# The last two experts of a decoder layer: the second half of their tokens in two parts of 128 columns

### What does this kernel compute?

```python
def _moe(x, rw, rb, w1, b1, w2, b2):            # D=128, FF=512, E=8, K=2, T=1024 tokens
    router_weights = jax.nn.softmax(xf @ rw + rb, axis=-1)
    topw, topi = jax.lax.top_k(router_weights, K)
    topw = jax.nn.softmax(topw, axis=-1)
    combine = jnp.zeros((T, E), xf.dtype).at[jnp.arange(T)[:, None], topi].add(topw)
    h = jax.nn.gelu(jnp.einsum('td,edf->etf', xf, w1) + b1[:, None, :], approximate=False)
    eo = jnp.einsum('etf,efd->etd', h, w2) + b2[:, None, :]
    out = jnp.einsum('etd,te->td', eo, combine)
...
x = _layernorm(x + _moe(x, ...), ln3_g, ln3_b)   # (x - mean) / sqrt(var + 1e-05) * g + b
```

### What was edited?

The second half of the last two experts' tokens is cut in two: the parts are now 256, 128 and 128 columns. Each of the two experts gets three downward products in place of two, and the last normalisation gets three parts in place of two, the last two of one tile of 128 tokens each, with their own statistics, root and store. The three transposed sums lie in three PSUM banks that the upward products have left. In VectorE's program the first part's `finish` now stands ahead of the last part's statistics.

```diff
-    JOBS = [(g, 0, CH) for g in range(STEPS - 2)] + [(STEPS - 2 + i % 2, i // 2 * HALF, HALF) for i in range(4)]
+    LAST = ((0, HALF), (HALF, P), (HALF + P, P))
+    JOBS = [(g, 0, CH) for g in range(STEPS - 2)] + [(STEPS - 2 + i, first, w) for first, w in LAST for i in range(2)]
...
-        PARTS = [(c * TPC, TPC) for c in range(CHUNKS - 1)] + [(TILES - TPC, TPC // 2), (TILES - TPC // 2, TPC // 2)]
-        LATE = len(PARTS) - 1
+        PARTS = [(c * TPC, TPC) for c in range(CHUNKS - 1)] + [(TILES - TPC + first // P, w // P) for first, w in LAST]
...
-            return act_ps if p < LATE - 1 else scores_ps[:, 0, p - LATE + 1, :]
+            return act_ps if p == 0 else scores_ps[:, (p - 1) // 2, (p - 1) % 2, :]
...
-                pe.wait_ge(acc_ready, (E, STEPS, STEPS + 2)[p])
+                pe.wait_ge(acc_ready, (E, STEPS, STEPS + 2, STEPS + 4)[p])
...
             down(STEPS)
             transpose_sum(1)
             down(STEPS + 1)
+            down(STEPS + 2)
             transpose_sum(2)
+            down(STEPS + 3)
+            transpose_sum(3)
...
-                if p < LATE - 1:
+                if p == 0:
...
             z1 = statistics(1)
             add_expert(STEPS + 1)
             centered = [center(1, z1)]
+            add_expert(STEPS + 2)
             z2 = statistics(2)
             centered.append(center(2, z2))
+            add_expert(STEPS + 3)
             finish(1, centered[0])
+            z3 = statistics(3)
+            centered.append(center(3, z3))
             finish(2, centered[1])
+            finish(3, centered[2])
```

More of the change, by code:

```diff
@@ L205, in build_decoder_layer @@
         l3chain, ve3_ready, rstd3_ready, y_ready, stored = (
-            sem("l3chain"), sem("ve3_ready"), sem("rstd3_ready"), [sem(f"y_ready{p}") for p in range(CHUNKS + 1)], sem("stored"))
+            sem("l3chain"), sem("ve3_ready"), sem("rstd3_ready"), [sem(f"y_ready{p}") for p in range(CHUNKS + len(LAST) - 1)], sem("stored"))
         chain_g = sem("chain_g")
```

### What does the profiler show before the change?

One profiled execution on the slowest core, in us unless ns is written; L12 is line 12 of the kernel. 1 busy time (PEld: TensorE's weight loads), 2 busy tenths in 40 slices (PEclk: granted clock), 3 DMA queues, 4 the chain that ended last, 5 costly groups with the idle time before them and its releaser, 6 DMA issues.

```text
span 185.8 us, 4770 instructions
## 1 busy us (share of the span) xinstructions
PE 174.4 (94%) x1742; PEld 128.4 (69%) x1742; DVE 158.3 (85%) x306; ACT 136.4 (73%) x243; POOL 95.3 (51%) x140
## 2 busy tenths in 40 slices
PE   6999799999999999998999999999999999999860
PEld 2467466657667656766788888887888888888750
DVE  4487788877998999997999799989988998777784
ACT  3347757878888768869997888879887889888600
POOL 7469999886699468876569999100000200000011
PEclk9999999999999999999999999999999999999998
DMA  4637402116115200221000591000048110000001
GB/s 112 189 55 177 127 4 64 30 30 185 25 44 153 58 4 0 60 63 54 5 0 13 178 288 38 0 0 0 0 120 276 64 45 14 4 0 0 0 0 56
DMA packets 15270, 11.77 MB, mean 63 GB/s; under 512 B 2904, under 2 KB 11904, under 8 KB 15248
## 3 DMA queue, kind: packets, MB, share of 16 engines
q1 hardware_dynamic: 14688, 11.28, 21.3%
q10 hardware_dynamic: 560, 0.20, 0.4%
HBM read 10.39 MB, written 0.56 MB: 59 GB/s over the span
## 4 chain that ended last, share of the span: by engine, by line
PE 73%; DVE 19%; issue 4%; ACT 1%; DMA 1%; DVEq 0%; ACTq 0%
PE probsT_ps L814 16%; PE scores_ps L797 7%; PE scores_ps L799 7%; PE scores_ps L798 7%; PE dve_ps L814 6%; PE scores_ps L635 5%; DVE rsum L965 5%; DVE probs L955 4%; PE probsT_ps L733 4%; PE scores_ps L696 3%; DVE top L942 3%; PE dve_ps L654 2%; PE scores_ps L703 2%; PE act_ps L583 2%; PE scores_ps L565 2%
## 5 line engine op out<-in xcount | busy, mean ns | idle before, releaser
L509 ACT ACTIVATE probs<-scores_ps,bias_cols 128x512 f32<-128x512 f32 x64 | 44.3, 696 | 13.7 <-PE scores_ps L799 11.5
L1051 DVE TENSOR_TENSOR h_lo<-probs,h_hi 128x512 fp32r<-128x512 f32 x64 | 46.2, 760 | 8.0 <-ACT h_hi L501 7.8
L501 ACT CAST h_hi<-probs 128x512 fp32r<-128x512 f32 x64 | 38.1, 625 | 0.0
L1323 POOL TENSOR_TENSOR rstd<-ve,neg_half 128x2 f32<-128x2 f32 (+1 forms) x3 | 2.8, 927 | 63.1 <-DVE ve L1090 63.1
L797 PE MATMUL scores_ps<-y2T_hi,w_hi 128*128 128x512 f32 x64 | 25.8, 404 | 0.0
L798 PE MATMUL scores_ps<-y2T_lo,w_hi 128*128 128x512 f32 x64 | 25.1, 392 | 0.0
L799 PE MATMUL scores_ps<-y2T_hi,w_lo 128*128 128x512 f32 x64 | 25.1, 392 | 0.0
L942 DVE TENSOR_REDUCE top<-scores_ps 128x16 f32<-128x1024 f32 x16 | 19.3, 1208 | 3.8 <-PE scores_ps L635 3.8
L455 ACT ACTIVATE probs<-probs 128x1024 f32<-128x1024 f32 x16 | 16.9, 1059 | 3.7 <-DVE probs L955 2.4
L955 DVE TENSOR_TENSOR probs<-scores_ps,top 128x1024 f32<-128x1024 f32 x16 | 19.4, 1215 | 0.1
L814 PE MATMUL probsT_ps<-h_hi,w_hi 128*128 128x512 f32 (+1 forms) x48 | 18.4, 382 | 0.5 <-DVE h_lo L1051 0.5
(11 more groups left out here) (171 smaller groups left out, 359.2 us busy)
## 6 DMA issues: line engine op xcount, KB each, us to landing
vals<-gates_dram SPq DMA_DIRECT2D x16, 256.0 KB, 5.6
raw_sb<-in_L_xattn_e_w SPq DMA_DIRECT2D x8, 256.0 KB, 3.1
x_sb<-in_L_xattn_e_w SPq DMA_DIRECT2D x8, 256.0 KB, 3.3
ctx_sb<-in_ctx SPq DMA_DIRECT2D x2, 256.0 KB, 6.3
spread<-keysT SPq DMA_DIRECT2D x32, 16.0 KB
x_sb<-in_x SPq DMA_DIRECT2D x1, 256.0 KB, 3.1
out<-x_sb SPq DMA_DIRECT2D x1, 256.0 KB, 2.3
out<-x_sb SPq DMA_DIRECT2D x2, 128.0 KB, 1.9
```

Of the source, the lines that this page charges most:

```text
L501: nc.scalar.copy(h_hi[:, n % (2 * FC), :], h_raw[:, n % 4, :]).then_inc(h_hi_ready, 1)
L509: nc.scalar.activation(h_raw[:, n % 4, :], up_bank(n), ACT.Gelu, bias=bias_cols[:, i:i + 1]).then_inc(gelu_ready, 1)
L1051: nc.vector.tensor_tensor(h_lo[:, slot, :], h_raw[:, n % 4, :], h_hi[:, slot, :].bitcast(F32), ALU.subtract).then_inc(h_lo_ready, 1)
```

### What were the times without the change?

| | before |
|---|---|
| device time, median of 3 runs | 186.5 us (186.32 to 186.99) |
| the profiled execution: its time, its span | 187.54 us, 185.8 us |
| TensorE, VectorE, ScalarE, GpSimd busy over the span | 94%, 85%, 73%, 51% |
| chain of waits, by engine | TensorE 73%, VectorE 19%, issue 4% |
| TensorE busy, last three of 40 slices | 80%, 60%, 0% |
| stores of the output: size, issue to landing | 256 KB 2.3 us; 128 KB 1.9 us (two) |

### Did it help?

New time over old: 1.0095, so slower.

The changed kernel takes 188.47 us (median of 4 runs, 187.96 to 188.55) against 186.5 us (4 runs, 186.32 to 186.99): a ratio of 1.0095 with a 95% interval from 1.0069 to 1.0122. Timed again beside the experiments, it took 188.19 us against 186.75, ratio 1.0086 (1.0055 to 1.0116). It is slower.

A forecast was written before the change was run, and what follows sets the result against it. VectorE was taken to set the end: sums +0.8 us, variance about +0.2, tail 2.4 in place of 3.1. Last sum near 182.6, output at 185.0, slightly shorter store: end 1.4 later, 187.9 us, range 187.0 to 189.5.

The forecast's parts named there:

- four sums of about 0.7 us in place of two of 0.98: VectorE's expert sums at the kernel's end: four of 128 columns cost 2.8 us where two of 256 cost 1.96, +0.8.
- a third small variance operation: VectorE's statistics in the last normalisation: one more small operation with its gaps adds about 0.2 us.
- A job of 128 columns takes TensorE as long as one of 256: TensorE's last downward jobs: weight loading holds twelve matmuls at 1.2 to 1.4 us, against some 1.4 at 256 columns.
- TensorE's end moves to about 182 us: Two more downward jobs put TensorE's end about 2.5 us later, when VectorE comes for the last sum anyway.
- The tail after the last sum falls from 3.1 to 2.4 us: From last sum to last scaling: one tile to transpose, measure and center instead of two, 2.4 us in place of 3.1.
- the store is slightly shorter: After the last output operation: about 2.3 us of store before the change, slightly less after; no size given for the saving.
- The first part's two scaling operations: On VectorE in the tail: 0.28 us each, now standing ahead of the last statistics.

### Why was the prediction right, and where it was off?

It forecast 187.9 us, slower, with a range of 187.0 to 189.5; measured were 188.47 and 188.19 us. The main cause is that the cut adds work to two engines that run nearly level at the end, because a part of half the width takes much more than half the time on VectorE and almost as long on TensorE. VectorE, which the prediction put first, is enough by itself: with TensorE put back to two jobs of 256 columns, and VectorE alone left in parts of 128, the kernel still took 188.2 us, a ratio of 1.0062 (1.0035 to 1.0090), and its end, from the first matmul of the first job after column 256 to the last output operation, took 8.82 us, where the whole change takes 8.92 and the kernel before 7.51. TensorE is enough by itself too: with its last two jobs alone done in halves, and VectorE at 256 columns as before, the kernel took 189.28 us and its end 9.87.

- *On VectorE four sums of about 0.7 us in place of two of 0.98, and a third small variance operation: 1.0 us more work.* Measured: sums of 0.68 against 0.94, and 1.1 us more work in all (159.4 against 158.3). The adding operation takes 0.69 us at 512 columns, 0.42 at 256, 0.29 at 128 and 0.19 at 32: most of a small one doesn't depend on its width. The Trainium skill, in "VectorE: DVE Perf Modes", section "The TRN2 errata — SBUF-src ops pay a fixed extra latency per instruction", puts a float32 addition of two tensors at (N + 151)/0.96 ns and warns that many small tiles pay the fixed part each. Estimates by that formula are 691, 424, 291 and 191 ns, and this case's traces agree.
- *A job of 128 columns takes TensorE as long as one of 256.* Forecast 1.2 to 1.4 us, measured 1.37 with the step to the next job. That the columns don't set the pace is shown by the width: matmuls start 0.119 us apart at 256 columns, 0.111 at 128 and 0.11 at 64. The forecast's reason, that every matmul loads its own 128x128 weights, fits, but no run left a load out. The Trainium skill, in "TensorE: Matmul & The Clock Gate", section "LDWEIGHTS (loading the stationary operand)", estimates a load by its columns over 1.2, which makes 107 ns for 128; the pace of 111 ns at the full granted clock agrees with that, though the profile's row of a single load lasts 0.19 us, overlapping the next. Its section "Back-to-back issue gap" has some 81 ns for a matmul of 128 columns in a stream with loads, which these float32r matmuls don't reach, so here the 111 ns decide.
- *TensorE's end moves to about 182 us, where VectorE comes for the last sum anyway.* Measured: its last product begins at 181.57, VectorE starts the last gating at 182.02. With TensorE's jobs put back to 256 columns VectorE took up its last sum 6.00 us after the first matmul behind column 256, with VectorE's sums cut to 32 columns 6.06 us after it, and with the whole change 6.10. So each engine alone holds the last sum almost as late as both do, and that the chain of waits names TensorE does not make it the cause. Relieving one of them gives back little by the traces: leaving out half of the narrow jobs' matmuls took 0.42 us off the end, cutting VectorE's narrow sums to 32 columns 0.22. By the timed medians it was more, 0.9 us and 0.4 us off 188.19, so what each would give back is known only roughly. TensorE's halves alone cost more than the change, because the tail then stays long.
- *The tail after the last sum falls from 3.1 to 2.4 us, and the store is slightly shorter.* This term was mis-sized. Measured: 3.07 to 2.15, and the store's part 2.28 to 1.96. It gave back 1.24 us where 0.7 and a little had been put down, since only one tile is left and its root has one column (0.55 us, where two took 0.70). The first part's two scaling operations, which were forecast to stand in the way of the last statistics, cost next to nothing: they ran beside the last transpose, which ended at 183.07, and the statistics began at 183.13. By the traces the end is thus 1.1 us later and not the forecast 1.4. The timed difference is more than either, 1.6 to 1.8 us by the ratios; that the forecast of the total lies so near is in part luck. A repeat of the change showed the same end (9.06 us) and no later start of it, so the remaining half microsecond is not explained; executions of one kernel differ by up to 1.7 us.

### What carries over to other kernels?

Cutting the last part finer shortens the tail behind it, but here every cut added a fixed price on both engines: about 0.4 us to each expert's sum on VectorE (two halves of 0.68 against 0.94), and a whole set of weight loads on TensorE. It pays only if the tail that falls away is longer than that; here the last sum came 2.47 us later, and the tail and the store gave back 1.24. Where a chain of waits names one engine and another one is a tenth of a microsecond behind, relieve each by itself before blaming the one that is named. And where executions of one kernel spread by more than the change, compare traces from a common event, not by their spans.

### What did the runs show of the hardware?

With only 64 columns multiplied in each narrow job, TensorE's granted clock fell from 1.00 to 0.50 (2.4 to 1.2 GHz) at about 178.4 us, though it was busy without a gap (2.00 of 2.00 us), and the matmuls with their weight loads went from 0.11 to 0.21 us apart. With the 128-column jobs at half their matmuls, and idle stretches of 0.64 and 0.55 us between them, it fell at about 179.3 us: from there the matmuls start 0.21 us apart too, and the last transpose took 0.47 us where it takes 0.33 at full clock. In the changed kernel's two traces all downward jobs ran at the full clock; in the second the clock fell at about 181.7 us (0.86 over the microsecond from 181, 0.50 after it), and the last transpose took 0.48 us in place of 0.33, which is the difference between 9.06 and 8.92.
